# One slot for each pair of heads in an attention and expert layer on eight cores

## What was changed

A slot now stands for a pair of heads, eight for each example. TensorE issues the first two score units, then both value products of the pair before, then the third unit, and then all other pieces of the slot. The value products are pieces as well: the bank `ps_y` is gone from the loop, the ring has four banks, and a value product takes its turn in it, as does what follows it. VectorE's order in a slot is: scaling of the previous slot's chunks, normalisation of both heads, then the other pieces. The parts of the routing chain and the splitting of weights stand at new slots.

```diff
 FIRST_SLOTS = [
-    [("tq", 1), ("tk", 1), ("qk1", 2)],
-    [("qk1", 3), ("qk1", 4)],
-    [("tq", 2), ("tk", 2), ("qk1", 5)],
-    [("qk1", 6), ("qk1", 7), ("ty", 0)],
-    [("tq", 3), ("tk", 3), ("v1", 0)],
-    [("v1", 1), ("v1", 2), ("al", 1), ("ty", 1)],
-    [("tq", 4), ("tk", 4), ("v1", 3), ("xT", 0)],
-    [("qk0", 0), ("ty", 2)],
-    [("tq", 5), ("tk", 5), ("qk0", 1)],
-    [("qk0", 2), ("qk0", 3), ("ty", 3)],
-    [("tq", 6), ("tk", 6), ("qk0", 4)],
-    [("qk0", 5), ("qk0", 6), ("ty", 4)],
-    [("tq", 7), ("tk", 7), ("qk0", 7), ("gl", 0)],
-    [("v0", 0), ("v0", 1), ("ty", 5)],
-    [("v0", 2), ("tq", 0), ("tk", 0)],
-    [("v0", 3), ("al", 0), ("ty", 6)],
+    [("tq", 1), ("tk", 1), ("qk1", 2), ("qk1", 3), ("qk1", 4)],
+    [("tq", 2), ("tk", 2), ("qk1", 5), ("ty", 0), ("qk1", 6), ("qk1", 7)],
+    [("tq", 3), ("tk", 3), ("v1", 0), ("ty", 1), ("v1", 1), ("v1", 2), ("v1", 3), ("xT", 0)],
+    [("tq", 4), ("tk", 4), ("qk0", 0), ("ty", 2), ("al", 1), ("qk0", 1), ("qk0", 2)],
+    [("tq", 5), ("tk", 5), ("qk0", 3), ("ty", 3), ("qk0", 4)],
+    [("tq", 6), ("tk", 6), ("qk0", 5), ("ty", 4), ("qk0", 6), ("qk0", 7), ("gl", 0)],
+    [("tq", 7), ("tk", 7), ("v0", 0), ("ty", 5), ("v0", 1)],
+    [("tq", 0), ("tk", 0), ("v0", 2), ("ty", 6), ("v0", 3), ("al", 0)],
 ]
 SECOND_SLOTS = [
-    [("tq", 1), ("tk", 1), ("qk1", 0), ("qk1", 1)],
-    [("qk1", 2), ("qk1", 3), ("ty", 7)],
-    [("tq", 2), ("tk", 2), ("qk1", 4), ("proj", 0)],
-    [("qk1", 5), ("qk1", 6), ("qk1", 7), ("ty", 0)],
-    [("tq", 3), ("tk", 3), ("v1", 0)],
-    [("v1", 1), ("xnT", 0), ("al", 1), ("ty", 1)],
-    [("tq", 4), ("tk", 4), ("route", 0), ("gate", 0), ("up", 0)],
-    [("v1", 2), ("v1", 3), ("gate", 1), ("up", 1), ("ty", 2)],
-    [("tq", 5), ("tk", 5), ("gate", 2), ("up", 2)],
-    [("gate", 3), ("up", 3), ("gate", 4), ("up", 4), ("ty", 3)],
-    [("tq", 6), ("tk", 6), ("gate", 5), ("up", 5)],
-    [("wT", 0), ("gate", 6), ("up", 6), ("gate", 7), ("up", 7), ("ty", 4)],
-    [("tq", 7), ("tk", 7), ("wbc", 0), ("wbc", 1), ("gate", 8), ("up", 8)],
-    [("wbc", 2), ("wbc", 3), ("wbc", 4), ("wbc", 5), ("ty", 5)],
-    [("wbc", 6), ("wbc", 7)],
-    [("ty", 6)],
+    [("tq", 1), ("tk", 1), ("qk1", 0), ("ty", 7), ("qk1", 1), ("qk1", 2), ("qk1", 3)],
+    [("tq", 2), ("tk", 2), ("qk1", 4), ("proj", 0), ("ty", 0), ("qk1", 5)],
+    [("tq", 3), ("tk", 3), ("qk1", 6), ("ty", 1), ("qk1", 7), ("v1", 0), ("v1", 1)],
+    [("xnT", 0), ("tq", 4), ("tk", 4), ("v1", 2), ("ty", 2), ("al", 1), ("route", 0), ("v1", 3), ("gate", 0), ("up", 0)],
+    [("tq", 5), ("tk", 5), ("gate", 1), ("up", 1), ("ty", 3), ("gate", 2), ("up", 2)],
+    [("tq", 6), ("tk", 6), ("gate", 3), ("up", 3), ("ty", 4), ("gate", 4), ("up", 4), ("gate", 5), ("up", 5)],
+    [("tq", 7), ("tk", 7), ("gate", 6), ("up", 6), ("ty", 5), ("wT", 0), ("gate", 7), ("up", 7), ("gate", 8), ("up", 8)],
+    [("wbc", 0), ("wbc", 1), ("wbc", 2), ("ty", 6)] + [("wbc", i) for i in range(3, 8)],
 ]
-SLOTS = {0: FIRST_SLOTS, 1: SECOND_SLOTS}
-
-PV_AFTER = (2, 0)
-
-RING = 3
+LAST_SLOT = []
+for slots, before in ((FIRST_SLOTS, False), (SECOND_SLOTS, True), ([LAST_SLOT], True)):
+    for m, slot in enumerate(slots):
+        if m or before:
+            slot[0:0] = [("pv", (2 * m - 2) % 16), ("pv", (2 * m - 1) % 16)]
+SLOTS = {0: FIRST_SLOTS, 1: SECOND_SLOTS, 2: [LAST_SLOT]}
+
+
+RING = 4
 ALL_PIECES = [(-1, *p) for p in PROLOGUE] + [(t, *p) for t in SLOTS for slot in SLOTS[t] for p in slot]
-
-PROJ_SLOT = 2
+RING_END = len(ALL_PIECES)
...
+def pvs(t, m):
+
+    return [p for p in SLOTS[t][m] if p[0] == "pv"]
+
+
+def others(t, m):
+
+    return [p for p in SLOTS[t][m] if p[0] != "pv"]
+
+
 def offset(t, kind, i):
 
     if t == -1:
         return 1
     if kind in ("xT", "qk0", "gl", "v0") or (kind in ("tq", "al") or kind == "tk") and i == 0:
         return 1
-    if kind in ("qk1", "v1", "tq", "tk", "al") or kind == "ty" and i < 7:
+    if t == 0 and kind in ("ty", "pv"):
+        return 0
...
-        ps_y = ctx.enter_context(nc.psum_tensor("ps_y", [P, BANK], F32))
         ps_w = [ctx.enter_context(nc.psum_tensor(f"ps_work{k}", [P, BANK], F32)) for k in range(RING)]
 
         def bank(t, kind, i=0):
 
             return ps_w[ALL_PIECES.index((t, kind, i)) % RING]
+
+        ps_y = ps_w[RING_END % RING]
+        EARLIER_BANK = ps_w[(RING_END + 1) % RING]
+        U_BANK = ps_s[0][0]
...
+            "pv": (y_normed, H, lambda i: i), "tq": (q_lo_ready, PAIRS, lambda i: i), "tk": (k_lo_ready, PAIRS, lambda i: i),
...
-                for s in range(H):
-                    m = s // 2
-                    if s % 2 == 0:
-                        for k in range(2):
-                            exps(t, m, k, 0)
-                            exps(t, m, k, 1)
-                    else:
-                        exps(t, m, 2, 0)
-                        exps(t, m, 2, 1)
-                    for kind, i in SLOTS[t][s]:
+                for m in range(PAIRS):
+                    for k in range(3):
+                        exps(t, m, k, 0)
+                        exps(t, m, k, 1)
+                    if m == 2:
+                        softplus(t, 0, 1)
+                    if t == 0 and m == 6:
+                        softplus(t, 1, 0)
+                    for kind, i in others(t, m):
                         piece(t, kind, i)
...
-                if h >= 1 or not first_head(t, off):
-                    pe.wait_ge(y_normed, nth(t, off, H, h - 1))
+                y = bank(t, "pv", h)
...
-                for s in range(H):
-                    m, b = s // 2, s % 2
-                    if b == 0:
-                        scores(t, m, 0)
-                        scores(t, m, 1)
-                    else:
-                        scores(t, m, 2)
-                    for kind, i in SLOTS[t][s][:PV_AFTER[b]]:
-                        piece(t, kind, i)
-                    if m >= 1:
-                        pv(t, 0, 2 * (m - 1) + b)
-                    elif t == 1:
-                        pv(t, -1, H - 2 + b)
-                    for kind, i in SLOTS[t][s][PV_AFTER[b]:]:
+                for m in range(PAIRS):
+                    scores(t, m, 0)
+                    scores(t, m, 1)
+                    for kind, h in pvs(t, m):
+                        piece(t, kind, h)
+                    scores(t, m, 2)
+                    for kind, i in others(t, m):
                         piece(t, kind, i)
...
                 earlier_down(0)
-                pv(B, -1, H - 2)
+                pe.wait_ge(exp_ready, nth(B - 1, 0, N_S, N_S - 3))
                 late_project(0, range(LAST))
-                pv(B, -1, H - 1)
+                piece(B, "pv", H - 2)
+                piece(B, "pv", H - 1)
                 late_project(1, range(LAST))
...
                 chain = route_chain(t, -1)
-                for s in range(H):
-                    m, b = s // 2, s % 2
-                    for kind, i in SLOTS[t][s][:PV_AFTER[b]]:
-                        piece(t, kind, i)
-                    if m >= 1:
-                        normalise_head(t, 0, 2 * (m - 1) + b)
-                    elif t == 1:
-                        normalise_head(t, -1, H - 2 + b)
-                    if (t, s) == (0, 0):
+                for m in range(PAIRS):
+                    if (t, m) == (0, 0):
                         for i in range(2):
                             scale_chunk(0, 0, 1, i)
-                    for kind, i in SLOTS[t][s - 1] if s else []:
+                    for kind, i in others(t, m - 1) if m else []:
                         if kind in ("qk0", "qk1"):
                             scale_chunk(t, offset(t, kind, i), int(kind[2]), i)
-                    if t == 1 and s == 3:
+                    if t == 1 and m == 2:
                         ln_apply("lna", normed, tiles(bank(t, "proj")), t, -1)
                         dve.wait_ge(ln_out["lna"], nth(t, -1, 1, 0))
                         dve.tensor_tensor(x1[:, :, :], normed[:, :, :], xres[:, :, :], ALU.add).then_inc(x1_ready, 1)
                         dve.wait_ge(x1_ready, nth(t, -1, 1, 0))
                         ln_statistics("ln2", rows(x1), t, -1)
-                    if t == 1 and s == 4:
-                        ln_apply("ln2", normed, rows(x1), t, -1)
-                    if t == 0 and s == 5:
+                    if t == 0 and m == 2:
                         ln_apply("ln1", normed, rows(xin), t, 1)
-                    if t == 0 and s == 14:
+                    for kind, h in pvs(t, m):
+                        normalise_head(t, offset(t, kind, h), h)
+                    if t == 1 and m == 5:
+                        route_weights(t, -1, chain)
+                    for n, (kind, i) in enumerate(others(t, m)):
+                        piece(t, kind, i)
+                        if t == 1 and m == 2 and n == 1:
+                            ln_apply("ln2", normed, rows(x1), t, -1)
...
-                    if t == 1 and s == 6:
```

(118 more changed lines are left out.)

## The program it belongs to

```python
def attention(x):
    q, k, v = (x @ W for W in (Wq, Wk, Wv))            # 16 heads of 64
    q, k = rmsnorm(q, q_rms_w), rmsnorm(k, k_rms_w)    # per head
    gate = softplus(k @ u_unit / 8)
    bias = -distance * softplus(omega) * slope * gate  # -inf above the diagonal
    return softmax(q @ k.T / 8 + bias) @ v @ Wproj

def experts(x):
    w = top-4 sigmoid scores in the 2 best of 4 groups, normalised, times 2.5
    return sum_e w[:, e] * down_e(silu(gate_e(x)) * up_e(x)) + shared(x)

x = x + layernorm(attention(layernorm(x)))
x = x + layernorm(experts(layernorm(x)))
```

## The kernel as it stood

| | us |
|---|---|
| median of 3 runs | 294.81 |
| lowest, highest | 292.98, 296.46 |
| profiled execution: its own time | 292.0 |
| profiled execution: span of the slowest core | 290.3 |

### Its profile

One profiled execution on the slowest core, in us unless ns is written; L12 is line 12 of the kernel. 1 busy time (PEld: TensorE's weight loads), 2 busy tenths in 40 slices (PEclk: granted clock), 3 DMA queues, 4 the chain that ended last, 5 costly groups with the idle time before them and its releaser, 6 DMA issues.

```text
span 290.3 us, 6676 instructions; the slowest of 8 cores (288.6 to 290.3 us)
## 1 busy us (share of the span) xinstructions
PE 243.9 (84%) x2675; PEld 195.3 (67%) x2675; DVE 175.4 (60%) x454; ACT 146.1 (50%) x305; POOL 102.2 (35%) x159
## 2 busy tenths in 40 slices
PE   0179649988999999999988499959998899996993
PEld 0167447666777877777966377737865688895892
DVE  2846974759438765645475927692557304689754
ACT  2237827875787796578148374524452302253300
POOL 2460440979045696209448402040202201321002
PEclk9999957999999999999999979986999999998999
DMA  4892000100000000000000000000000000001001
GB/s 136 261 281 87 2 0 2 38 1 2 2 2 1 2 3 2 0 2 2 2 0 2 1 2 0 3 0 2 2 0 2 3 2 0 2 0 36 0 3 36
DMA packets 5550, 6.76 MB, mean 23 GB/s; under 512 B 1200, under 2 KB 3632, under 8 KB 5520
## 3 DMA queue, kind: packets, MB, share of 16 engines
q1 hardware_dynamic: 5168, 6.06, 7.2%
q10 hardware_dynamic: 352, 0.28, 0.3%
HBM read 5.82 MB, written 0.52 MB: 22 GB/s over the span
## 4 chain that ended last, share of the span: by engine, by line
PE 48%; DVE 24%; ACT 8%; issue 8%; POOL 7%; DMA 3%; SPq 0%; POOLq 0%; DVEq 0%; ACTq 0%
PE ps_y L968 9%; PE ps_scores L940 9%; PE ps_work L910 4%; POOL rms L567 3%; PE ps_work L917 3%; PE ps_work L912 3%; PE ps_work L911 3%; DMA hT<-in_Wq 3%; PE ps_work L1040 2%; PE ps_scores L944 2%; PE ps_work L976 2%; DVE qk L1392 2%; ACT probs L691 2%; DVE q_lo L1362 2%; ACT q_hi L699 1%
## 5 line engine op out<-in xcount | busy, mean ns | idle before, releaser
L691 ACT ACTIVATE probs<-ps_scores 128x384 f32<-128x384 f32 (+1 forms) x96 | 44.1, 538 | 25.1 <-PE ps_scores L944 24.9
L556 POOL TENSOR_SCALAR_AFFINE_SELECT probs<-probs 128x384 f32<-128x384 f32 x64 | 30.0, 501 | 73.0 <-ACT probs L691 73.0
L968 PE MATMUL ps_y<-v,probs 128*64 128x66 f32 x1280 | 44.4, 224 | 2.2 <-DVE y_pair L1356 1.9
L968 PEld LDWEIGHTS ps_y<-v,probs 128*64 128x64 f32 x1280 | 40.1, 137 | 7.1 <-issue 5.4
L567 POOL TENSOR_TENSOR rms<-msq,neg_half 128x8 f32<-128x8 f32 x24 | 40.1, 1672 | 2.0
L1362 DVE SCALAR_TENSOR_TENSOR q_lo<-ps_work,wqk,q_hi 128x512 fp32r<-128x512 f32 x16 | 12.0, 748 | 41.8 <-ACT q_hi L699 41.8
L940 PE MATMUL ps_scores<-q_lo,k_hi 64*128 64x256 f32 (+2 forms) x128 | 30.3, 470 | 1.0 <-DVE k_lo L1369 1.0
L751 ACT ACTIVATE sq<-ps_work 128x512 f32<-128x512 f32 x32 | 19.2, 599 | 23.3 <-PE ps_work L912 20.8
L910 PE MATMUL ps_work<-w_lo,xT_hi 128*128 128x512 f32 x48 | 23.3, 485 | 6.8 <-issue 5.1
L1392 DVE TENSOR_TENSOR qk<-qk,rms 128x512 f32<-128x512 f32 x29 | 21.5, 763 | 10.2 <-POOL rms L567 9.8
L917 PE MATMUL ps_work<-consts,qk 128*128 128x128 f32 x128 | 19.6, 298 | 5.1 <-DVE qk L1392 5.1
(11 more groups left out here) (216 smaller groups left out, 504.5 us busy)
## 6 DMA issues: line engine op xcount, KB each, us to landing
hT<-in_gate_up_T SPq DMA_DIRECT2D x3, 256.0 KB, 7.4
dn<-in_down_T SPq DMA_DIRECT2D x1, 576.0 KB, 9.6
xin<-in_x SPq DMA_DIRECT2D x2, 256.0 KB, 3.3
hT<-in_Wk SPq DMA_DIRECT2D x2, 256.0 KB, 5.2
hT<-in_Wq SPq DMA_DIRECT2D x2, 256.0 KB, 7.7
probs<-in_WkT SPq DMA_DIRECT2D x1, 512.0 KB, 5.9
hT<-in_Wv SPq DMA_DIRECT2D x2, 256.0 KB, 7.1
wp<-in_Wproj SPq DMA_DIRECT2D x1, 512.0 KB, 9.8
```

The source lines that it names most:

```text
L556: last = pool.affine_select(out=v, in_=v, compare_op=ALU.is_ge, fill=0.0, base=0, pattern=[[0, len(cols)], [1, P]], channel_multiplier=-1)
L691: act.activation(pr[2 * (m % 2) + b][:, c0:c0 + n], ps_s[(3 * m + k) % 2][b][:, skipped:skipped + n], ACT.Exp).then_inc(exp_ready, 1)
L968: last = pe.matmul(ps_y[rows_, i * P:i * P + VW], pr[h % 4][:, at:at + P // 2], vg[g][:, j, c:c + VW], start=(j == 0), stop=(j == i))
```

## Expected

TensorE was taken as the bound in the attention loop, busy 29.58 of 30.00 us. Terms -5.3 (fewer changes), -5.0 (waits), +3 (weighing) and +2 (scaling) summed to -5.3 us: 289.5 us, between 283 and 298.

## Measured

The edit cost 1.7% of the run time.

| | before | changed |
|---|---|---|
| median | 293.89 us (4 runs) | 298.52 us (4 runs) |
| lowest, highest | 291.85, 296.46 | 297.14, 301.0 |
| ratio, 95% interval | | 1.017, 1.010 to 1.024 |
| profiled execution: its time, its span | 292.0, 290.3 | 301.0, 299.3 |

Slower, and 0.5 us above the range of the prediction. A later comparison of the same two kernels, 12 runs of the changed one, gave 296.29 us and a ratio of 1.005 (1.000 to 1.010); the experiments come back to that. Medians are of all runs, whereas ratios and their intervals leave out the slow ones, in which the cores of one die ran longer at a lower clock or the whole took over 1.5% more than the kernel's fastest, so a ratio is not quite that of two medians.

What follows compares the result with a forecast made beforehand.

Steps and rivals of the forecast that it cites:

- Fewer changes between kinds of product: TensorE, attention loop: four changes per pair of heads instead of seven, 0.11 us each, 48 fewer, 5.3 us less.
- Two waits gone: TensorE: output transposition behind its normalisation (3.1 us) and value product waiting for its single bank (1.9 us) should go.
- The 3.6 us behind the routing chain: TensorE's wait of 3.6 us for the routing chain on VectorE was to stay in some slot.
- VectorE's scaling ahead of the normalisation: VectorE scales chunks, waiting on GpSimd's power, before freeing a value bank; reaches TensorE in slots with three or four chunks, about 2 us.
- Weighing products: Second example, eight in one stretch: VectorE needs 5.4 us, TensorE has about 2.4 us of work; 3 us lost.
- Half clock: TensorE's clock falling after the longer waits; no term in the sum, named only in the rival.
- the rival: VectorE's bunched queue holds four banks about 1 us in most slots, clock falls: about 299 us; slower by over 1% 0.23.

## Looking back

### Why the prediction was wrong

The prediction was 289.5 us, 283 to 298, and faster; measured were 298.52 us against 293.89 (ratio 1.017, 1.010 to 1.024), and 296.29 (1.005, 1.000 to 1.010) when the pair was measured again. The main cause of this outcome: VectorE now scales the previous slot's chunks, each behind a power of 1.64 us on GpSimd, before it normalises the heads, and so gives the value products' banks back late. TensorE waits 8.2 us for that on core 7 (7.9 to 9.8 by core), and the clock falls to half behind most of the longer waits. With the normalisation put ahead of the scaling, in all slots but one, the kernel took 287.44 us (0.974 of the kernel before, 0.968 to 0.981); with the order kept and the power made a multiplication, 283.03 us (0.967).

- **Fewer changes between kinds of product, 5.3 us less: right, and short by 0.6.** Counted from a core's first exponential to its end, with time at half clock counted half, TensorE's work fell from 214.0 to 207.3 us. With the ring of four banks alone, and the order of products as before, it was 213.2, so 5.9 us belong to the regrouping, 0.12 us for each of the 48 changes where 0.11 was assumed. That the changes are what cost it is inferred from this match; no run took away a single one. By the Trainium skill, "TensorEngine Tiling (Array Packing)", Key Properties, a change of the tiling mode drains the engine. The trace agrees so far as there is a cost: two value products back to back reach the next score product 2.48 us after their start (51.93 to 54.41), where one alone took 1.32 us (79.96 to 81.28, before), so 2.64 for two.
- **Two waits gone, 5.0 us: right, and short by one.** The transposition behind its normalisation (3.1 us) and the value product behind its one bank (1.9 us) no longer wait. The 3.6 us behind the routing chain, forecast to stay in some slot, went too.
- **VectorE's scaling ahead of the normalisation, about 2 us: the step that failed.** The mechanism was named, its size was not worked out, and it measured 8.2 us of waits and much of the half clock behind them. In slot 1 of the first example, scaling three chunks behind three powers put the normalisation at 58.35 us where the value products had ended at 54.41, and TensorE had only the third score unit and two transpositions (54.41 to 56.66) ahead of the chunk that takes the first of those banks. Waits of 2.4, 1.9 and 3.0 us came in three of the five slots that follow three or four chunks, 8.2 us with the smaller ones. The price could have been read in the kernel before, where one scaling behind a power comes 2.5 us after the other, with the normalisation ahead of both (core 7, VectorE):

```profile
56.37 0.42 DVE L1356 TENSOR_TENSOR y_pair<-ps_y,rsum 128x256 f32<-128x256 f32 x1
56.71 0.69 DVE L1392 TENSOR_TENSOR qk<-qk,rms 128x512 f32<-128x512 f32 x1
59.21 0.69 DVE L1392 TENSOR_TENSOR qk<-qk,rms 128x512 f32<-128x512 f32 x1 [1.81 <-POOL rms L567]
```

  Three of them in a row are about 5 us from the first to the last, and TensorE had 2.25 us of work to put against it.
- **Not seen: 3.5 us behind the layer norm.** A value product takes its turn in the ring, and the bank four places back was the output projection's, held until its norm was applied. With the projection two places later in its slot the waits moved to other pieces (1.2 us were left behind the layer norm, those behind the normalisations grew from 8.2 to 10.9) and the kernel took 295.0 us.
- **Weighing products, 3 us: the mechanism right, the terms off.** Taken for it were 5.4 us of VectorE against about 2.4 of TensorE; VectorE took 4.87 us for the eight and TensorE 3.1 (no run shows the 2.4), and the wait is 2.0 us. Behind it six of eight cores lost another 1.7 us to half clock, which was in no term. Moving three of the eight a slot earlier, in exchange for the last gate and up product, left a wait of 1.8 us and the kernel at 298.35 us. From the last exponential to the end the changed kernel takes 63.9 us for 60.6 before, and with the normalisation first still 63.7: this part of the loss is not the main cause's.
- **Half clock: left out of the sum.** It stood only in the rival. It grew from 6.3 to 10.0 us, by 3.7, as much as the waits (24.5 to 28.1).

With the measured terms: 6.7 less work, 3.6 more waits, 3.7 more half clock, 0.6 us more from the first exponential on, where the traces show 0.5 (244.9 to 245.4; 246.9 in the changed kernel's second profiled execution). The rival of the prediction, VectorE bunched behind GpSimd and the clock falling with it, named the mechanism, though not its shape: it had the banks held for about 1 us in most slots, and most of the waiting came in three slots, at 1.9 to 3.0 us each. That its 299 us lies only 0.5 above the first median is in part luck, as it is 2.7 above the second. The 4.6 us between the first two medians are mostly not from this stretch: in the profiled execution one core had its first exponential at 52.4 us for 41.7 to 46.1 on the others. Whether the change has a part in that stays open.

### What to carry to other kernels

When work of one kind is bunched on the engine that bounds, look at what the engine that frees its buffers does between: put the step that frees a buffer ahead of the step that waits for a third engine. Here that one exchange turned a loss of 0.5 to 1.7% into a gain of 2.6%. And price a new wait twice: its own length, and the slow stretch behind it, which cost 1.7 us on the six cores that had it behind the wait of 2.0 us.

### What the runs showed of the hardware

- Waits of TensorE of 2.0 to 3.5 us in an otherwise busy stretch were followed by 3.4 us or more at half clock, on some cores and not on others of the same execution. Behind the same 2.0 us wait of the changed kernel six cores had it (63.8 to 64.1 us from the last exponential to the end) and two, cores 0 and 5, had not (62.2). In the kernel before, core 7 had it behind a wait of 1.5 us too.
- GpSimd's power on 128 x 8 elements took 1.64 us (median of 24 on core 7, at most 2.03) and a multiplication in its place 0.20, and with the preceding step and the handshakes VectorE saw one power every 2.5 us where three followed each other. GpSimd's busy time fell from 72.0 to 38.7 us in core 7's loop when the power became a multiplication.
- The lead-in differs between cores: first exponentials from 40.1 to 52.4 us over the profiled executions, and by up to 10.7 us within one. On the latest core the small load of the norm's weights took 9.57 us on its chain (8.12 on core 0 of the same execution), and the first chunk's product began at 20.96 us (17.60). That is half of the 6.6 us between the two cores' first exponentials; the rest came after it. The start of the late core's chain:

```profile
5.57 9.57 DMA wcol<-in_k_rms_w
...
20.96 0.77 PE ps_work L907
```
